# Build-time planner for the order of attention's steps in a fused transformer layer

### What does this kernel compute?

```python
q = jnp.einsum('bse,hed->bhsd', x, Wq)
k = jnp.einsum('bse,hed->bhsd', x, Wk)
v = jnp.einsum('bse,hed->bhsd', x, Wv)
scores = jnp.einsum('bhsd,bhtd->bhst', q, k) / jnp.sqrt(jnp.asarray(dh, x.dtype))
causal = jnp.tril(jnp.ones((s, s), dtype=bool))
scores = jnp.where(causal, scores, jnp.asarray(-jnp.inf, x.dtype))
attn = jax.nn.softmax(scores, axis=-1)
out = jnp.einsum('bhst,bhtd->bhsd', attn, v)
```

### What was edited?

A class keeps a clock for each of TensorE, ScalarE and VectorE from constants for the cost of each step, and picks, one after the other, the step that would wait least. Equal waits are ranked by whether ScalarE or VectorE is short of work. The same steps are made, the instructions of each step are the same, and the number of banks, slots and max steps ahead at a turn's ends is the same.

```diff
--- before.py
+++ after.py
@@ -512,55 +512,147 @@
     return with_lifts(max_stream()[:lead])
+def score_width(q, u):
+    return 512 - max(u - 4 * q, 0) * P
+def max_width(step):
+    _, b, q, qt, pair, ch = step
+    return (qt + 1) * P if ch == q else 512
+HANDOVER = 0.1
+PE_COST = {"score": 0.01, "mask": 0.06, "lift": 0.25, "turn": 0.5}
+DVE_COST = {"max": 0.15, "lift": 0.43, "negate": 0.3, "place": 1.04, "turn": 0.78, "add": 0.68}
+class Plan:
+    def __init__(self, first, final):
+        self.blocks, self.order = attention_blocks(), []
+        self.units = [(b, q, u) for b, q in self.blocks for u in range(4 * (q + 1))]
+        lead, stream = FIRST_LEAD if first else LEAD, max_stream()
+        self.stream = with_lifts(stream[lead:] + ([] if final else stream[:LEAD]))
+        self.steps = sum(o[0] == "max" for o in self.stream)
+        self.extra = NORM_AHEAD if final else {}
+        self.pe = self.act = self.dve = self.cut = self.copied = self.row_free = 0.0
+        self.exp, self.value, self.slot, self.placed = [], [], [0.0, 0.0], {}
+        self.made, self.turns = 0, []
+        through = 0
+        for b, q in self.blocks:
+            through += 8 * (q + 1)
+            if through <= lead:
+                self.placed[b, q] = 0.0
+    def choices(self):
+        out, s, v, n = [], len(self.exp), len(self.value), len(self.units)
+        if s < GRP * n:
+            x, h = divmod(s, GRP)
+            block = self.units[x][:2]
+            if v >= x - 1 and block in self.placed:
+                free = self.exp[s - 3] if s >= 3 else 0.0
+                out.append(("score", max(free, self.placed[block]) + HANDOVER))
+        if v < n and s >= GRP * (v + 1):
+            ready = self.exp[GRP * v + 3]
+            out.append(("value", max(ready, self.copied if self.units[v][2] == 0 else 0.0) + HANDOVER))
+        if self.turns:
+            out.append(("turn", max(self.slot[-2], self.copied) + HANDOVER))
+        if self.stream:
+            kind = self.stream[0][0]
+            if kind == "lift":
+                out.append(("lift", max(self.slot[-2], self.cut) + HANDOVER))
+            elif self.made - self.due() < 6 or s == GRP * n or not out:
+                out.append(("max", self.slot[-2] + HANDOVER))
+        return out
+    def due(self):
+        return self.steps * len(self.exp) / (GRP * len(self.units))
+    def rank(self, choice):
+        kind, ready = choice
+        wait = round(max(ready - self.pe, 0.0) / 0.2)
+        if kind == "score":
+            return wait, 0.0 if self.act < self.pe else 3.0
+        if kind in ("max", "lift"):
+            ahead = self.made - self.due()
+            return wait, (1.0 if self.dve - self.pe < 1.0 else 4.0) + (1.5 if ahead > 4 else -1.5 if ahead < -4 else 0.0)
+        return wait, 1.2 if kind == "turn" else 2.0
+    def score(self):
+        x, h = divmod(len(self.exp), GRP)
+        b, q, u = self.units[x]
+        width = score_width(q, u)
+        self.pe += width / 2400 + PE_COST["score"] + (PE_COST["mask"] if u >= 4 * q else 0.0)
+        begin = max(self.act, self.pe + HANDOVER, self.value[x - 2] + HANDOVER if x >= 2 and h == 0 else 0.0)
+        self.act = begin + 0.12 + width * 0.00077
+        self.exp.append(self.act)
+        self.order.append(("score", b, q, u, h))
+        if h == GRP - 1:
+            self.order += self.extra.get(x, [])
+    def products(self):
+        v = len(self.value)
+        b, q, u = self.units[v]
+        self.pe += score_width(q, u) / 512
+        self.value.append(self.pe)
+        self.order.append(("value", b, q, u))
+        if u == 4 * q + 3:
+            self.order.append(("copy", b, q))
+            self.act = self.copied = max(self.act, self.pe + HANDOVER) + 0.55
+            self.turns.append((b, q))
+    def slot_step(self, kind):
+        step = ("turn",) + self.turns.pop(0) if kind == "turn" else self.stream.pop(0)
+        self.order.append(step)
+        if kind == "max":
+            width = max_width(step)
+            self.pe += 2 * (width / 2400 + 0.005) + (2 * PE_COST["mask"] if step[5] == step[2] else 0.0)
+            self.dve = max(self.dve, self.pe + HANDOVER) + DVE_COST["max"] + 2 * width * 0.00105
+            self.made += 1
+        else:
+            self.pe += PE_COST[kind]
+            self.dve = max(self.dve, self.pe + HANDOVER, self.row_free if kind == "lift" else 0.0) + DVE_COST[kind]
+        self.slot.append(self.dve)
+        if kind == "turn":
+            self.order.append(("add",) + step[1:])
+            self.dve += DVE_COST["add"]
+    def no_slot(self):
+        while self.stream and self.stream[0][0] in ("negate", "place"):
+            step = self.stream.pop(0)
+            self.order.append(step)
+            self.dve += DVE_COST[step[0]]
+            if step[0] == "negate":
+                self.cut = self.dve + 1.1
+            else:
+                self.row_free = self.placed[step[1:3]] = self.dve
+    def run(self):
+        self.no_slot()
+        while len(self.value) < len(self.units) or self.stream or self.turns:
+            kind, ready = min(self.choices(), key=self.rank)
+            self.pe = max(self.pe, ready)
+            if kind == "score":
+                self.score()
+            elif kind == "value":
+                self.products()
+            else:
+                self.slot_step(kind)
+            self.no_slot()
+        return self.order
 def attention_order(first, final):
-    stream = max_stream()
-    stream = with_lifts(stream[FIRST_LEAD if first else LEAD:] + ([] if final else stream[:LEAD]))
-    tiles = [(b, q, u) for b, q in attention_blocks() for u in range(4 * (q + 1))]
-    per_batch = len(tiles) // BATCH
-    last_block = per_batch - 4 * QBLK
-    early = 2 * per_batch + 4 - LEAD
-    order = []
-    at = made = 0
-    for x, (b, q, u) in enumerate(tiles):
-        y = x % per_batch + 1
-        if y <= last_block:
-            target = early * y // last_block
-        else:
-            target = early + (2 * per_batch - early) * (y - last_block) // (per_batch - last_block)
-        target += (x // per_batch) * 2 * per_batch
-        if first:
-            late = LEAD - FIRST_LEAD
-            target += late
-            ramp = ((0, 0), (4, 17), (12, 41), (24, 73))
-            for (x0, m0), (x1, m1) in zip(ramp, ramp[1:]):
-                if x0 <= x < x1:
-                    target = min(target, m0 + (m1 - m0) * (x + 1 - x0) // (x1 - x0))
-        mine = []
-        while at < len(stream) and (made < target or stream[at][0] != "max"):
-            mine.append(stream[at])
-            made += stream[at][0] == "max"
-            at += 1
-        cut = 1
-        before = 2 if mine else 3
-        order += [("score", b, q, u, h) for h in range(before)] + mine[:cut]
-        if x:
-            order.append(("value",) + tiles[x - 1])
-        order += [("score", b, q, u, h) for h in range(before, GRP)]
-        if x and tiles[x - 1][:2] != tiles[x][:2]:
-            order.append(("copy",) + tiles[x - 1][:2])
-        turn = x > 1 and tiles[x - 2][:2] != tiles[x - 1][:2]
-        if turn:
-            order.append(("turn",) + tiles[x - 2][:2])
-        order += mine[cut:]
-        if turn:
-            order.append(("add",) + tiles[x - 2][:2])
-        if final and x in NORM_AHEAD:
-            order += NORM_AHEAD[x]
-    order += [("value",) + tiles[-1], ("copy",) + tiles[-1][:2], ("turn",) + tiles[-1][:2], ("add",) + tiles[-1][:2]]
-    return order
+    return Plan(first, final).run()
 def phase_attention(nc, env, qk_parts, max_rows, following, win_t, wout_t, taps_t):
```

### Where does the old version spend its time?

The page is one execution under the profiler, slowest core; times in us unless marked ns, Lnnn a source line. Parts: engine busy times, 40 slices in busy tenths (PEclk is TensorE's granted clock), DMA queues, the critical chain, the costliest instruction groups (busy, mean ns, idle before and its releaser), DMA issues. The chain is left out here.

```text
span 1932.8 us, 32207 instructions
## 1 busy us (share of the span) xinstructions
PE 1795.5 (93%) x11318; PEld 1090.3 (56%) x11318; DVE 1140.2 (59%) x1424; ACT 978.7 (51%) x1898; POOL 780.4 (40%) x1103
## 2 busy tenths in 40 slices
PE   6978999999999999999999875999999999999995
PEld 5733333333333334333333464888888888888885
DVE  5578778687877868778687465333333333333336
ACT  5624566666666666566667761333333333333335
POOL 5642425354343544345343631333333333333324
PEclk9979999999999999999999996999999999999998
DMA  6656256283463835639233481226254562635333
GB/s 197 204 128 122 77 118 144 93 162 118 103 153 88 165 108 116 136 88 182 91 102 101 183 292 65 68 68 204 69 153 135 191 205 69 202 76 201 101 91 93
DMA packets 115011, 254.34 MB, mean 132 GB/s; under 512 B 13454, under 2 KB 64532, under 8 KB 110740
## 3 DMA queue, kind: packets, MB, share of 16 engines
q1 hardware_dynamic: 92140, 205.70, 38.7%
q0 software_dynamic: 22720, 46.58, 9.9%
HBM read 167.17 MB, written 85.07 MB: 131 GB/s over the span
## 5 line engine op out<-in xcount | busy, mean ns | idle before, releaser
L831 ACT ACTIVATE at_probs<-at_ps_s 128x512 f32<-128x512 f32 (+3 forms) x1280 | 595.8, 535 | 378.7 <-PE at_ps_s L776 218.6
L856 DVE TENSOR_REDUCE at_mx<-at_ps_m 128x2 f32<-128x1024 f32 (+3 forms) x640 | 658.3, 1061 | 151.4 <-PE at_ps_m L732 83.6
L1424 PE MATMUL mx_ps_xz<-w_buf,mx_h_hi 128*128 x1420 | 454.8, 401 | 2.6 <-DVE mx_h_lo L1562 2.6
L776 PE MATMUL at_ps_s<-at_q,at_k 108*128 108x512 bf16 (+3 forms) x1280 | 372.9, 359 | 24.9 <-DVE at_q L874 15.5
L732 PE MATMUL at_ps_m<-at_k,at_q 96*128 96x512 bf16 (+3 forms) x1280 | 364.2, 357 | 23.0 <-DVE at_mx L856 15.3
L794 PE MATMUL at_ps_o<-at_probs,at_v 128*32 128x512 f32 (+3 forms) x2560 | 304.9, 549 | 3.3 <-ACT at_o_t L839 1.2
L776 PEld LDWEIGHTS at_ps_s<-at_q,at_k 108*128 108x128 bf16 x1280 | 107.7, 98 | 352.3 <-ACT at_probs L831 240.2
L1424 PEld LDWEIGHTS mx_ps_xz<-w_buf,mx_h_hi 128*128 128x128 f32 x1420 | 258.6, 190 | 55.6 <-issue 3.2
L1424 PE MATMUL mx_ps_xz<-w_buf,mx_h_lo 128*128 x710 | 282.3, 398 | 0.0
L1581 DVE TENSOR_TENSOR mx_a_lo<-mx_ps_ho,mx_a_hi 128x512 fp32r<-128x512 f32 x71 | 49.1, 692 | 314.6 <-ACT mx_a_hi L1541 314.6
L732 PEld LDWEIGHTS at_ps_m<-at_k,at_q 96*128 96x128 bf16 x1280 | 115.6, 100 | 129.8 <-DVE at_mx L856 40.8
(11 more groups left out here) (207 smaller groups left out, 2387.8 us busy)
## 6 DMA issues: line engine op xcount, KB each, us to landing
wexp<-ex_out SPq DMA_DIRECT2D x96, 512.0 KB, 3.0
w_buf<-wexp SPq DMA_DIRECT2D x32, 1536.0 KB, 12.5
ex_raw<-win_t SPq DMA_DIRECT2D x80, 256.0 KB, 7.5
ex_taps<-taps_t SPq DMA_DIRECT2D x64, 256.0 KB, 5.5
qk_parts<-pj_part SPq DMA_DIRECT2D x32, 384.0 KB, 2.9
at_q<-qk_parts SPq DMA_DIRECT2D x42, 256.0 KB, 9.9
at_k<-qk_parts SPq DMA_DIRECT2D x42, 256.0 KB, 11.2
sb_res<-x SPq DMA_DIRECT2D x8, 512.0 KB, 7.2
```

Source lines behind the costliest of these rows:

```text
L776: ins = pe.matmul(ps_s[:, s % S_BANKS, 0:width], kb[b][0:S_ROWS, h, u * P:(u + 1) * P], qb[b][0:S_ROWS, h, q0:q0 + width], start=True, sto ...
L831: act.activation(probs[:, unit % 2, h, 0:width], ps_s[:, s % S_BANKS, 0:width], ACT.Exp, scale=SCORE_SCALE).then_inc(exped, 1)
L856: dve.tensor_reduce(mx[:, q % 2, qt, 2 * pair:2 * pair + 2, ch], ps_m[:, slot, :, 0:width], AX.X, ALU.max).then_inc(slot_read, 1)
L1424: ins = pe.matmul(out, a[:, h[0], h[1]], z, start=first and k == 0, stop=last and k == 2)
```

### How long did it take before?

| | |
|---|---|
| median of 3 runs | 1933.89 us (1933.5 to 1939.89) |
| profiled execution, its own time | 1934.81 us |
| its span | 1932.8 us |
| TensorE busy (whole span) | 1795.5 us, 93% |
| VectorE busy | 1140.2 us, 59% |
| ScalarE busy | 978.7 us, 51% |
| GpSimd busy | 780.4 us, 40% |
| max reductions on VectorE, L856 | 640, 658.3 us |
| exponentials on ScalarE, L831 | 1280, 595.8 us |
| window 500:550 (attention): PE, DVE, ACT busy | 48.55, 43.16, 31.80 us of 50 |
| window 600:650 (attention): PE, DVE, ACT busy | 48.42, 40.18, 32.12 us of 50 |
| window 650:700 (attention): PE, DVE, ACT busy | 47.12, 38.21, 29.81 us of 50 |

### What did the forecast say?

TensorE was taken as nearly the bound in attention, VectorE's busy 38 to 43 us of each 50 us as a second. Of about 80 us of waiting, about 30 us would come back: 1904 us, range 1866 to 1940.

### Faster or slower?

Slower: a run takes 2.8% more time than it did.

The changed kernel takes 1988.2 us (median, 1986.86 to 1989.97) against 1933.7 us (1929.81 to 1939.89) of the kernel before in the same comparison: ratio 1.0278, 95% interval 1.0258 to 1.0299. It is 54 us slower. The profiled span is 1984.9 us.

What follows compares the result with a forecast made beforehand.

Steps and rivals of the forecast that it cites:

- A full unit on TensorE has hardly 0.1 us to win: Attention: a full unit takes 2.96 us with little TensorE idle, so a better order wins hardly 0.1 us.
- the rest lies at diagonal units and block ends: Attention: narrow scores meet full-width max steps and a slot stays taken; about 80 us of waiting lies there.
- A third to a half of some 80 us comes back: Attention: of about 80 us waiting at diagonal units and block ends, the planner wins back about 30 us.
- the same sum: Attention scores: 957 us, against 835 us of content, some 20 us lower clock and 20 us start; about 80 us left.
- The planner moves max steps by up to six to where VectorE runs dry.: Attention: the planner shifts max steps by up to six to feed VectorE, part of getting about 30 us back.
- The strongest way to the other side: Attention: 0.1 us handover places steps too tightly; TensorE loses 0.1 x 320 = 32 us, 1965 us; chance of slower 0.13.
- VectorE waits 53.1 us at the turns: Attention block ends: VectorE's 53.1 us wait, taken with the taken slot as part of the misfitting pattern.
- Nothing outside attention changes: Rest of the kernel: no change in time expected outside attention.
- TensorE's wait for placed rows: Attention: TensorE's 15.5 us wait, taken as part of the misfit of narrow scores and full-width max steps.

### Why was the prediction wrong?

The prediction was 1904 us, with a range of 1866 to 1940, and 0.74 on faster; the kernel took 1988.2 us, 54 us more than before.

The main cause is one line of the planner: `due` spreads a turn's max steps (the products from which VectorE takes the maxima) evenly over its scores. A block's scores may not start before all its max steps are made. The even spread throws away the lead of 32 steps that the final turn starts with, and cannot make up for the short lead of 11 in the first: 54 steps are due at unit 24 of that turn, where the fourth block needs 69. The missing steps are then made in one go ahead of a block, 19 in a row before the last one of the final turn. VectorE reduces one each 1.2 us, ScalarE stood idle for 28.9 us there, and the first and the final turn grew by 19.0 and 40.3 us while the two middle ones shrank by 4.7 and 2.6. With that function alone changed, so that steps are due when blocks need them, the planner's kernel took 1912.0 us, 24 us less than the kernel before; with the old pattern kept and only the final turn's max steps made late, up to 24 in a row, the kernel took 1996.0 us.

Point by point:

- **A full unit on TensorE has hardly 0.1 us to win; the rest lies at diagonal units and block ends.** In line with the runs: in a middle turn the blocks of 8 units went from 24.3 to 21.8 us, where half the units are diagonal, and a block of 12 and one of 16 units together did not gain (in the second turn 82.5 to 84.4 us in the first batch, 80.7 to 80.3 in the second).
- **A third to a half of some 80 us comes back, about 30 us.** A little high as a potential: 24 us with the pacing mended (by turn 9.7, 4.6, 7.8 and 2.8 us). The change as made got 7.3 us in the middle turns and nothing elsewhere. The 80 us themselves were counted from a row that leaves out the first ten scores: the scores run for 969 us, not 957, so by the same sum some 94 us are waiting.
- **"The planner moves max steps by up to six to where VectorE runs dry."** This is the step that failed. I took six as a bound on how far max steps can stray from where they are needed. It bounds how far they run ahead of `due`, and `due` is an even spread, not the blocks' need. By the planner's list, 102 steps were due at unit 64 of the final turn and 128 needed; the planner had 109 made when the last block came up, and put the other 19 in a row. The limit held the planner back until then and is dropped when nothing else can be picked, so the burst is legal for it. The diff showed all of this, and the division that would have told (128 steps over 80 units, all needed by unit 64) was not done. The sum put the cost of late steps at nothing; the two turns that have them took 19.0 and 40.3 us more.
- **The strongest way to the other side: steps placed 0.1 us too tightly, 32 us, 1965 us.** The right side, with the wrong mechanism. With the planner's handover set to 0.22 us the kernel took 1983.5 us, and with the planner in the middle turns alone it took 1927.2 us, 0.5% less than before. The planner's order does cost time in one place, and the handover constant is not why: in the last block of all, which has no max steps beside it, a full unit takes 2.56 us in place of 2.40, with either constant and also with the pacing mended. There the planner puts two scores ahead of a value where the pattern puts three, and ScalarE sits idle 0.50 us before each unit in place of 0.33. Over a dozen units that is some 2 us.
- **VectorE waits 53.1 us at the turns (the transposes at block ends), a sign of the loss.** It was not: with the pacing mended the wait was still 53.5 us, in a kernel 24 us faster. TensorE's wait for placed rows, 15.5 us before, went down to 2.3 us in that kernel, but it had also gone down, to 13.7 us, in the kernel that was 54 us slower, where the time went into the max steps ahead of the placing. Neither total tells what a better order is worth.
- **Nothing outside attention changes.** Right: the four turns account for 52.0 of the span's 52.1 us.

The lower clock came with the burst and cost little. The granted clock was 0.61 over the 27 us of the longest burst, so TensorE fell to its 1.2 GHz level while it waited for VectorE between products; there VectorE set the pace, since two products at 0.42 us from start to start take less than VectorE's 1.2 us for them. That 0.42 us is (1.90 - 0.63) / 3 from a row of four products, 0.63 us being the length of a single one nearby (a single product takes about 0.38 us and the next starts after 0.22 at full clock). The Trainium skill, on the page "TensorE: Matmul & The Clock Gate", section "Wait — 56ns, not 53.3ns?", gives 426.7 ns from start to start for 512 columns at the low level and 215.7 ns at the high one; the trace agrees with both. The block behind the burst ran at 0.93 in place of 1.00. With the steps due when needed the mean clock of the whole kernel was 0.971, above the 0.965 of before.

TensorE's busy share would have misled here: 92% after and 93% before, and 18.7 of the 27 us of the burst count as busy although TensorE kept waiting for slots, in part because a product counts for 0.63 us at the low clock and for 0.38 at the high one. The Trainium skill, on the page "Perfetto Trace Analysis", section "Identifying the Most-Contended Engine", says that matmul busy time is no good measure of the distance to the roofline, because pipelined instructions look smaller in the trace. This case agrees that it is no good measure, but here it made TensorE look busier than its work was.

One thing stays open: the changed kernel's second and third turn walk the same list, and took 230.9 and 236.2 us. The kernel before has such a difference too (235.6 and 238.8 us), the one with the pacing mended has none (231.0 twice). It wasn't tried why.

### What carries over to other kernels?

A list scheduler needs deadlines: when a piece of work gates a later stage, pace it by the position where it is needed, and not by an even share of the whole, above all in a first or last round whose amount of work differs. Before judging a planner's order on the chip, look at its longest run of one kind of step, and walk the old order with the planner's own clocks as well: by those clocks the final turn ended at 255.9 us against 220.7 for the old order, the first at 272.2 against 253.6 and a middle one at 220.6 against 230.4, so the planner's own constants foretold the loss that its step-by-step choice could not see. (For a middle turn they promised 9.8 us; 4.7 and 2.6 came.) In the trace, one long idle stretch of an engine that is usually fed is the sign of such a burst; totals of busy time hide it.

### What did the runs show of the hardware that was not expected?

Late work came with a clock penalty, but a small one: over two bursts of max steps the granted clock was 0.61 (27 us, the change) and 0.54 (34 us, the old pattern with late steps), and in the last blocks behind them 0.93 and 0.96 where it had been 1.00.

```profile
1076.00:1110.00 34.00, 23.47 (x66) 5.43 (x65) 29.08 (x27) 0.07 (x1) 4.46 (x7) 0.54 0.00 0
1110.00:1148.00 38.00, 34.17 (x219) 8.83 (x217) 12.99 (x39) 31.47 (x66) 25.81 (x47) 0.96 0.26 91
```

These two lines are windows of the kernel with the old pattern and late steps: its longest burst, and the last block behind it. From copy to copy that block took 35.3 us behind its burst, at 0.96, and 35.4 us in the kernel before, at 1.00 and without one, so the low clock at its start cost nothing that can be seen.
